# A graph convolution's low-rank branch folded into its weights, and linear attention normalised tile by tile

### What does this kernel compute?

```python
xn = _layernorm(x)                                    # called x3 in the kernel
# graph part
h = relu(xn @ Wd + bd) @ Wu + bu + xn                 # Wd 768x24, Wu 24x768
h = relu(gcn(h, W1, b1))                              # W1 768x256; gcn: A_norm @ (h @ W1) + b1
gnn = gcn(h, W2, b2)                                  # W2 256x768
# linear attention, on x + gnn: the kernel's names are hin, vk, vv, vq, at, vo
h = layernorm(xn) * ln_in_g + ln_in_b                 # a norm of a norm: "hin"
q, k, v = split(h @ w_qkv)                            # 768 each
kv = sum(l2norm(k) * v, over the nodes)               # one row of 768
attn = l2norm(q) * kv
mix = (layernorm(attn) * ln_out_g + ln_out_b) @ w_proj
x = x + gnn + mix
x = x + spline_network(layernorm(x))                  # its input is called x4
```

### What does the change do?

Four things change. The projection up is not computed for the nodes: Wu and bu are transposed and multiplied by W1 once (packets wuT and F, 25 rows, the last one bu W1), and the product with W1 takes x3 directly, with one more matmul per tile on the 24 relu rows and a row of ones. The attention's input norm takes its variances from the statistics of x3 instead of computing them anew; its transposes stand between the tiles of ca, and its affine step is in the eviction on ScalarE. Queries are multiplied by kv directly, their l2 norm enters as an addition to the epsilon of the norm "at", and queries, norm, transposes and outputs go tile by tile, as does the norm x4. Weights of the values and half of the output product get places of their own, the graph weights are loaded earlier, and some small arrays move.

```diff
-            sp.wait_ge(packet_ready, packets["so", NTAU - 1, 1] + 1)
             load(wd, A["L1_gnn_Wd"].rearrange("(k p) r -> p k r", p=P), "wd")
             load(wu, A["L1_gnn_Wu"], "wd")
+            load(w1c, A["L1_gnn_W1"].rearrange("(k p) n -> p k n", p=P), "wd")
             sp.wait_ge(ev("rowb_used"), 3)
             load(rowb[0:TILE, 0:HID], A["L1_gnn_b1"].partition_broadcast(TILE), "rowb")
             sp.wait_ge(ev("ln_x3"), NT)
             load(WA[0:120], A["spill_w"][0:120], "wa_back")
             load(WA[120:TILE], A["spill_w"][120:TILE], "wa_back")
-            sp.wait_ge(packet_ready, packets["ah", KT - 1, 1] + 1)
-            for key in (("cW1",), ("cW2",)):
-                send(key)
+            send(("cW2",))
+            send(("vWk", 0))
+            sp.wait_ge(packet_ready, packets["cg", NT - 1] + 1)
+            send(("vWk", 1))
             sp.wait_ge(ev("rowb_used"), 4)
             load(rowb[0:TILE], A["L1_gnn_b2"].partition_broadcast(TILE), "rowb")
+            sp.wait_ge(packet_ready, packets["T", "hin", NT - 1] + 1)
+            for b in range(2):
+                load(vWv[b].rearrange("p (k n) -> p k n", k=KT), square(A["L1_mix_w_qkv"], 2 * D + HALF * b), "vWv")
+            sp.wait_ge(packet_ready, packets["cb", 1, 1] + 1)
+            load(vWp0.rearrange("p (k n) -> p k n", k=KT), square(A["L1_mix_w_proj"], 0), "vWp0")
             for key in order:
-                if key[0] in ("vWk", "vWv", "vWq", "vWp"):
+                if key[0] in ("vWq", "vWp"):
                     send(key)
 
...
+            pool.memset(uT, 1.0).then_inc(ev("u_ones"), 1)
...
+            pe.wait_ge(ev("wd"), 48)
+            g = take_slot("wuT")
+            for k in range(KT):
+                mm = pe.transpose(slot(g)[:, RANK * k:RANK * k + RANK], wu[:, k * P:k * P + P], ident[0:RANK, 0:RANK])
+            ready(mm)
+            pe.wait_ge(ev("wu_turned"), 1)
+            g = take_slot("F")
+            for k in range(KT):
+                mm = pe.matmul(slot(g)[0:RANK + 1, 0:HID], wuT[:, k, :], w1c[:, k, :], start=(k == 0), stop=(k == KT - 1))
+            ready(mm)
+
             def down(n):
-                if n == 0:
-                    pe.wait_ge(ev("wd"), 32)
                 for i in range(NT if n else 5):
                     emptied(pe, "T", "x3", i)
                 g = take_slot("ad", n)
                 ready(columns(g, n, RANK, [(wd[:, k, :], xT[:, k, :]) for k in range(KT)]))
 
-            for i in range(NT):
-                pe.wait_ge(ev("ln_x3"), i + 1)
-                g = take_slot("T", "x3", i)
+            def turn(s, i, rows):
+                pe.wait_ge(ev("ln_" + s), i + 1)
+                g = take_slot("T", s, i)
                 for k in range(KT):
                     o = slot(g)[:, 512 * (k // 3) + TILE * (k % 3):512 * (k // 3) + TILE * (k % 3) + TILE]
-                    mm = pe.transpose(o, H[:, i, k * P:k * P + P], ident[0:TILE, 0:TILE])
+                    mm = pe.transpose(o, rows[:, i, k * P:k * P + P], ident[0:TILE, 0:TILE])
                 ready(mm)
+
+            for i in range(NT):
+                turn("x3", i, H)
                 if i == 6:
                     down(0)
             down(1)
-            gone(pe, "ad", 1)
-            for k in range(KT):
-                for n in range(2):
-                    g = take_slot("ah", k, n)
-                    ready(columns(g, n, P, [(wu[:, k * P:k * P + P], uT)]))
-            w = weights("cW1")[:, 0:KT * HID].rearrange("p (k n) -> p k n", k=KT)
-            gone(pe, "ah", KT - 1, 1)
-            for i in range(NT):
+            emptied(pe, "F")
+            emptied(pe, "ad", 0)
+            for i in range(NT):
+                if i == 4:
+                    emptied(pe, "ad", 1)
                 g = take_slot("cg", i)
                 for k in range(KT):
-                    mm = pe.matmul(slot(g)[0:TILE, 0:HID], haT[:, k, i * TILE:i * TILE + TILE], w[:, k, :],
-                                   start=(k == 0), stop=(k == KT - 1))
-                ready(mm)
-            gone(pe, "cg", NT - 1)
-            pe.wait_ge(ev("wa_back"), 32)
+                    pe.matmul(slot(g)[0:TILE, 0:HID], xT[:, k, i * TILE:i * TILE + TILE], w1c[:, k, :],
+                              start=(k == 0), stop=False)
+                ready(pe.matmul(slot(g)[0:TILE, 0:HID], uT[:, i * TILE:i * TILE + TILE], WF, start=False, stop=True))
             for j in range(NT):
+                turn("hin", j, H)
+                if j == 0:
+                    for i in range(NT):
+                        emptied(pe, "cg", i)
+                    pe.wait_ge(ev("wa_back"), 32)
                 g = take_slot("ca", j)
                 for i in range(NT):
                     mm = pe.matmul(slot(g)[0:TILE, 0:HID], WA[:, i, j * TILE:j * TILE + TILE], G1[:, i, :],
@@ -1222,7 +1250,9 @@
                     g = take_slot("cb", f, n)
                     ready(columns(g, n, P, [(G2[:, i, f * P:f * P + P], WA[:, i, :]) for i in range(NT)]))
             w = weights("cW2")[:, 0:2 * D].rearrange("p (k n) -> p k n", k=2)
-            gone(pe, "cb", 1, 1)
+            for f in range(2):
+                for n in range(2):
+                    emptied(pe, "cb", f, n)
             for i in range(NT):
                 g = take_slot("co", i)
                 for b in range(2):
@@ -1232,25 +1262,35 @@
                 ready(mm)
 
 
-            transposes("hin", hin, "ln_hin")
-            pe.wait_ge(ev("T_hin_aff"), 1)
-            token_major("vk", xT, ("vWk", 0), ("vWk", 1))
-            token_major("vv", xT, ("vWv", 0), ("vWv", 1))
+            token_major("vk", xT, ("vWk", 0), ("vWk", 1), after="hin")
+            pe.wait_ge(ev("vWv"), 32)
+            for i in range(NT):
+                token_tile("vv", i, xT, vWv[0], vWv[1])
             pe.wait_ge(ev("kv_in"), 1)
-            gone(pe, "vv", NT - 1)
+            for i in range(NT):
+                emptied(pe, "vv", i)
             g = take_slot("vkv")
             for b in range(2):
                 for i in range(NT):
                     mm = pe.matmul(slot(g)[0:TILE, 512 * b:512 * b + HALF], rk[:, i:i + 1].broadcast_to([TILE, TILE]),
                                    vK[:, i, b * HALF:b * HALF + HALF], start=(i == 0), stop=(i == NT - 1))
             ready(mm)
-            token_major("vq", xT, ("vWq", 0), ("vWq", 1))
-            transposes("at", H, "ln_at")
-            pe.wait_ge(ev("T_at_aff"), 1)
-            token_major("vo", xT, ("vWp", 0), ("vWp", 1))
-
-
-            transposes("x4", H, "ln_x4")
+            a, b = weights("vWq", 0), weights("vWq", 1)
+            for i in range(NT):
+                token_tile("vq", i, xT, a, b)
+                if i >= 2:
+                    turn("at", i - 2, H)
+            pe.wait_ge(ev("vWp0"), 16)
+            b = weights("vWp", 1)
+            for i in range(NT):
+                emptied(pe, "T", "at", i)
+                token_tile("vo", i, atT, vWp0, b)
+                if i < 2:
+                    turn("at", NT - 2 + i, H)
+                else:
+                    turn("x4", i - 2, H)
+            turn("x4", NT - 2, H)
+            turn("x4", NT - 1, H)
             for o in range(2):
...
+            act.wait_ge(ev("cols"), 16 * 7)
+
+            def turned_affine(s, i, dst, w):
+                g = take(act, "T", s, i)
+                for k in range(KT):
+                    o = slot(g)[:, 512 * (k // 3) + TILE * (k % 3):512 * (k // 3) + TILE * (k % 3) + TILE]
+                    ins = act.activation(dst[:, k, i * TILE:i * TILE + TILE], o, ACT.Identity,
+                                         bias=gb_c[:, w + 1, k:k + 1], scale=gb_c[:, w, k:k + 1])
+                    if k < KT - 1:
+                        own.step(ins)
+                give(ins, g)
+
+            root()
+            for i in range(NT):
+                turned_affine("hin", i, xT, 0)
...
+            for i in range(NT):
+                g = take(act, "vk", i)
                 own.settle()
-                act.activation(norm, norm, ACT.Sqrt).then_inc(ev("l2"), 1)
-                if name == "vk":
-                    g = take(act, "vkv")
-                    leave(g, kvrow.rearrange("p (b n) -> p b n", b=2), banks(g, HALF)[0:TILE])
-            root()
-            transposed("at")
-
-
-            root()
-            transposed("x4")
+                own.step(squared(g, rk, i))
+                leave(g, vK[:, i, :].rearrange("p (b n) -> p b n", b=2), banks(g, HALF)[0:TILE])
+            own.settle()
+            act.activation(rk, rk, ACT.Sqrt).then_inc(ev("l2"), 1)
+            g = take(act, "vkv")
+            leave(g, kvrow.rearrange("p (b n) -> p b n", b=2), banks(g, HALF)[0:TILE])
+            for i in range(NT):
+                g = take(act, "vq", i)
+                act.wait_ge(ev("q_norm"), i)
+                squared(g, rq, i).then_inc(ev("q_norm"), 1)
+                root_of(i)
+                if i >= 2:
+                    turned_affine("at", i - 2, atT, 2)
```

(181 more changed lines are left out.)

### What did one profiled run look like?

How to read it: one execution, slowest core, us unless ns; L and a number is a source line. 1 busy time by engine, 2 the same in 40 slices (tenths; PEclk the granted TensorE clock), 3 DMA queues, 4 the chain that set the end, 5 groups by cost and what they waited for, 6 DMA issues and landing times.

```text
span 3160.8 us, 33593 instructions
## 1 busy us (share of the span) xinstructions
PE 2801.1 (89%) x13527; PEld 1971.8 (62%) x13527; DVE 1612.7 (51%) x2217; ACT 923.6 (29%) x974; POOL 333.0 (11%) x314
## 2 busy tenths in 40 slices
PE   4777899999989889699956989996879999899999
PEld 4777565688876556477743855553457777555555
DVE  8999679889973444311133230004267777522220
ACT  3666310077751232111110011011054444321110
POOL 5556230000000011100030000000000000000000
PEclk9999999999999899799976999997989999999999
DMA  9700431121030301477755100000020100200000
GB/s 248 265 0 0 110 94 59 42 71 57 34 64 6 84 7 52 140 250 261 259 150 115 33 17 0 30 30 29 0 80 27 40 27 29 105 10 10 10 10 10
DMA packets 123619, 226.60 MB, mean 72 GB/s; under 512 B 18535, under 2 KB 91788, under 8 KB 123006
## 3 DMA queue, kind: packets, MB, share of 16 engines
q1 hardware_dynamic: 107746, 178.79, 19.0%
q0 software_dynamic: 15760, 46.20, 4.6%
HBM read 158.92 MB, written 66.01 MB: 71 GB/s over the span
## 4 chain that ended last, share of the span: by engine, by line
PE 72%; DVE 18%; issue 3%; DMA 3%; ACT 2%; DVEq 1%; POOL 1%; SPq 0%; ACTq 0%; POOLq 0%
PE ps L939 20%; PE ps L1283 13%; PE ps L1267 13%; DVE arena L1660 5%; PE ps L1163 4%; PE ps L1129 4%; PE ps L956 4%; PE ps L1175 4%; DVE arena L1790 2%; DVE arena L1791 2%; PE ps L1216 1%; DVE small L1689 1%; PE ps L1208 1%; PE ps L1039 1%; DMA arena<-in_x_dram 1%
## 5 line engine op out<-in xcount | busy, mean ns | idle before, releaser
L939 PE MATMUL ps<-arena 128*125 128x384 f32 x2160 | 719.8, 496 | 28.3 <-DVE arena L2124 12.8
L939 PEld LDWEIGHTS ps<-arena 128*125 128x125 f32 x2160 | 412.4, 192 | 324.7 <-issue 34.5
L1283 PE MATMUL ps<-arena 128*125 128x384 f32 x1280 | 414.5, 488 | 14.2 <-DVE arena L2164 14.2
L1267 PE MATMUL ps<-arena 128*128 128x312 f32 (+1 forms) x1536 | 407.2, 428 | 15.2 <-DVE arena L2164 15.2
L1267 PEld LDWEIGHTS ps<-arena 128*128 128x128 f32 x1536 | 292.5, 191 | 129.6 <-issue 16.8
L1283 PEld LDWEIGHTS ps<-arena 128*125 128x125 f32 x1280 | 241.0, 188 | 187.6 <-issue 16.1
L1295 ACT ACTIVATE arena<-ps 128x750 f32<-128x750 f32 (+4 forms) x175 | 133.2, 792 | 722.0 <-PE ps L939 206.3
L890 PE MATMUL ps<-arena 128*125 128x152 bf16 x3200 | 244.2, 234 | 67.2 <-DVE arena L1660 65.6
L2164 DVE SCALAR_TENSOR_TENSOR arena<-arena 128x1250 f32<-128x1250 f32 (+1 forms) x170 | 231.4, 1383 | 114.5 <-PE ps L1267 110.9
L890 PEld LDWEIGHTS ps<-arena 128*125 128x125 f16 x3200 | 222.8, 138 | 88.6 <-DVE arena L1660 87.7
L1727 DVE SCALAR_TENSOR_TENSOR arena<-ps,arena 125x768 f32<-125x768 f32 x30 | 28.7, 956 | 379.1 <-PE ps L1283 291.9
(11 more groups left out here) (296 smaller groups left out, 2875.2 us busy)
## 6 DMA issues: line engine op xcount, KB each, us to landing
arena<-in_L_ffn_W_dram SPq DMA_DIRECT2D x34, 1152.0 KB, 7.0
xs_rows<-arena SPq DMA_DIRECT2D x1, 30720.0 KB, 99.5
arena<-xs_rows SPq DMA_DIRECT2D x17, 768.0 KB, 7.9
y_rows<-arena POOLq DMA_DIRECT2D x34, 384.0 KB, 3.3
arena<-in_kw_dram SPq DMA_DIRECT2D x24, 512.0 KB, 5.7
arena<-al_dst POOLq DMA_DIRECT2D x18, 625.0 KB, 4.9
arena<-in_kw_dram SPq DMA_DIRECT2D x6, 1536.0 KB, 9.9
arena<-in_x_dram SPq DMA_DIRECT2D x2, 3600.0 KB
```

What stands on the lines that cost most here:

```text
L939: mm = pe.matmul(slot(g)[0:TILE, 512 * half:512 * half + HALF], xt[:, k, i * TILE:i * TILE + TILE], w[:, k, :], start=(k == 0), stop=(k == ...
L1267: mm = pe.matmul(slot(g)[:, 512 * b:512 * b + wd_], w[:, r % 2, ORDER[p], o * P:o * P + P], feat[place(f)][:, lo + b * wd_:lo + b * wd_ + ...
L1283: mm = pe.matmul(slot(g)[0:TILE, 512 * b:512 * b + HALF], fv[:, q, :], w2c[m][q][:, b * HALF:b * HALF + HALF], start=(p == 0 and q == 0), ...
```

### How fast was the old version?

| what | value |
|---|---|
| median of three runs | 3164.07 us (3160.25 to 3165.71) |
| profiled execution: time / span | 3162.54 us / 3160.8 us |
| granted TensorE clock, mean over the span | 0.948 |
| TensorE matmuls busy | 2801.1 us (89%) |
| TensorE weight loads busy | 1971.8 us (62%) |
| VectorE busy | 1612.7 us (51%) |
| ScalarE busy | 923.6 us (29%) |
| GpSimd busy | 333.0 us (11%) |

### What happened to the run time?

The kernel now needs 3.7% less time.

The changed kernel takes 3042.34 us (median of four runs, 3040.09 to 3049.38) against 3162.16 us for the kernel before: a ratio of 0.9626, 95% interval 0.9605 to 0.9647, or 120 us less. One of the four executions of the kernel with its tables made late took 6629.88 us; without it, its median is 3055.26 instead of 3055.43 us.

A forecast was written before the change was run, and what follows sets the result against it. TensorE was taken as the bound, standing still in seams between stages that the change fills. Savings of 27 + 20 + 6 + 31 + 12 + 5 = 101 us gave 3063 us, range 3044 to 3090.

The forecast's parts named there:

- the sum of 101 us: All predicted savings added: 27 + 20 + 6 + 31 + 12 + 5 us, giving 3063 us.
- the first predicted term: The saving of about 27 us from folding the graph weights into one product.
- Graph weights: Projection up, wait for weights and product with W1, 62.5 us together, become one stage of 36 us: about 27 us saved.
- Attention's input: Before linear attention: the 27.0 us seam goes, its transposes cost about 7 us between aggregation matmuls: 20 us saved.
- the values' wait: Value product's weights come early, so the 86.0 us stage loses 5.8 us of waiting, summed as 6 us.
- Queries to the spline network: Queries and outputs: the 38.0 us seam goes, transposes stay as 7 us, 31 saved; 12 more before the next stage.
- the last seam: From the last product to the next stage's first operation, 22.8 us: 12 us saved, 5 us of transposes moved forward.
- Clock: With shorter seams, stages that begin at 0.96 should begin at full clock: perhaps 5 us saved.
- The way to a slower kernel: 30 interleaved transposes each expose 5.1 us of VectorE and ScalarE work, fold at slow clock: about 3192 us; slower, chance 0.02.

### Why the prediction missed its range

The prediction was 3063 us (3044 to 3090); 3042.34 us lies 1.7 us below. Of such a margin part is chance: the kernel before measured 3164.07 us when the sum was made and 3162.16 us in the comparison. Its direction and its mechanism, that TensorE is the bound and stands still in seams which the change fills, are what was measured. The main cause of the outcome is that the attention's seams are gone: with the attention alone put back as it was, the changed kernel takes 3122.07 us, so 79.7 of the 120 us are there. The folded weights with their earlier loads and GpSimd's early tables, which that run keeps, gain the other 39 us.

Point by point, by the starts of the same work in the two traces:

- **The step that failed: the sum of 101 us began at the graph weights.** It put at nothing that the change also lets GpSimd make small routing tables earlier. Before, TensorE waited 11.3 us for the last of them, in an earlier part of the kernel; 2.8 us of that wait are left, for VectorE. The trace shows 12.1 us gained ahead of the first predicted term: 8.5 of waiting, 1.1 in the 60 records behind the wait, 1.9 in the experts' first product, which no run ties to the change, and 0.6 ahead of the wait. Made late again in the changed kernel, the tables cost 13.1 us (3055.43 us, inside the predicted range); made early alone in the kernel before, they save 8.8 us (3152.28 us). The edit was told of as small arrays that move, and no wait was looked up for it; the wait stood among TensorE's waits in the trace of the kernel before.
- **Why such a small thing cost so much.** The last select on GpSimd, 128 by 64, lasted 8.05 us beside a VectorE addition of two SBUF arrays of 8.19 us, and ended 0.16 us after it; away from one it lasts 0.29 us. The Trainium skill, "SBUF — State Buffer", section "Who interferes with whom", says that a VectorE instruction with two SBUF inputs contends with a GpSimd instruction that reads SBUF, and that the loser fully blocks. The trace agrees: two selects, at 1139.28 us in the kernel before and at 1078.82 us in the changed one, both end 0.15 to 0.16 us after such an addition. With the tables made late at their new addresses the select took 8.05 us again.
- **Graph weights, 27 us predicted.** 28.0 us measured, or 28.9 with the products down in front of it. The rate was right for a wrong reason: 0.241 us a record was that of a stage with a mean clock of 0.90, and 2 us were added for a slow beginning. The 140 records took 34.0 us at full clock from the first one (120 at 0.233 us, 20 with the 25-row operand at 0.31 us); the stretch before them, with the two products down, had a clock of 0.68. Of the gain 11.0 us are the wait for W1, which is now loaded earlier. No run loads it earlier without the fold, so how much of the 28 us needs the fold is open.
- **Attention's input, 20 us, and the values' wait, 6 us.** The seam gives 27.4 us and the ten transposes within the aggregation cost 6.7 us, so 20.7. Keys and values together are 11.5 us shorter: 5.8 of waiting and 5.7 of clock.
- **Queries to the spline network, 31 + 12 us.** Measured 30.6 + 17.3, or 44.6 without the 3.3 us of clock in the first (next point). The total nearly came out, its parts did not. The transposes moved forward were subtracted from the last seam, where they do not stand: all 17 tiles of them between the first query and the last output cost 10.9 us (0.64 each tile), 12 were budgeted in the two terms. The last seam itself gave more than its 12 us, as 22.9 us became 5.6, and the part ahead of it less than its 31.
- **Clock, 5 us.** This term was too small. Measured are about 9: 5.7 in keys and values, and 3.3 in the outputs (20 tiles at 7.74 us are 154.8, against 77.4 and 80.7 before). The kernel before has three stages that begin slowly behind a seam or a wait (columns of the stretches: length, busy time and count of TensorE, its weight loads, VectorE, ScalarE and GpSimd, granted clock, DMA share, GB/s):

```profile
1904.00:1920.00 16.00, 16.00 (x42) 8.99 (x42) 0.00 (x0) 1.60 (x3) 0.00 (x0) 0.83 0.01 1
...
1990.00:2010.00 20.00, 20.00 (x55) 11.51 (x56) 1.92 (x2) 0.00 (x0) 0.00 (x0) 0.88 0.12 42
...
2200.00:2220.00 20.00, 19.84 (x52) 11.36 (x53) 2.02 (x3) 0.00 (x0) 0.00 (x0) 0.84 0.00 0
```

  The products of these three stages, keys, values and outputs, took 80.48, 80.02 and 80.74 us, against 77.42 us for as many in the queries at full clock. The kernel after runs from 1687.5 to 2177 us at 1.00. So a seam or wait costs its own length here and about 3 us more in the products behind it.
- **The way to a slower kernel**, that each tile's chain of VectorE and ScalarE is exposed, did not come about. Tripling VectorE's statistics in 20 tiles, some 39 us of added work, left the median within the spread of the runs (3046.26 us, 3.9 us more).

Without the 12.1 us ahead of it, the gain would have been about 108 us where 101 were predicted, and the time about 3054 us, within the range, as in the run with the tables made late (3055.43 us).

### What carries over to other kernels?

Where one engine is the bound and stands still while another works through all tiles, put the other's work tile by tile under the products: here VectorE kept almost all of its work (1598.3 us of 1612.7), and 80 us went, with the values' weights loaded early among them. Then interleave the transposes too: with TensorE's queries, transposes and outputs as whole stages again the kernel took 3057.58 us, 15 us more. The first ten transposes then took 19 us, as their evictions need 2.1 us a tile on ScalarE against 0.64 us on TensorE, and the outputs behind them began at a clock of 0.85. And read every hunk of a diff, also those that only move a wait or an address: look up each engine's waits for the lines that it touches, since a wait of 11 us may stand in a stage that the change's title does not name.

### What did the runs show of the hardware that was not expected?

- A GpSimd select of 0.29 us became one of 8.05 us beside a VectorE addition with two SBUF inputs; the profile shows it as busy time, not as a wait. Only its end, 0.16 us behind the other's, gives it away.
- The product with the folded weights was granted the full clock from its first product, although the stretch before it had 0.68. At the same place in the kernel before the projection up, whose stationary operand has 24 rows, had 0.61 while TensorE was busy for 21.32 of 22.50 us. No run separates the reasons.
- ScalarE's eviction of a transposed tile in six pieces of 128 by 125 with a scale and a bias takes about 2.2 us (43.6 us for 120 pieces); the same tile in one piece without them takes 0.80 us.
